# Coefficients, down-weight mean, ternary pieces and one normalisation moved within a gated FFN kernel

### What is the reference?

```python
def act_quant(x):
    scale = 127.0 / jnp.clip(jnp.max(jnp.abs(x), axis=-1, keepdims=True), 1e-05, None)
    return jnp.clip(jnp.round(x * scale), -128.0, 127.0) / scale
def weight_quant(w):
    scale = 1.0 / jnp.clip(jnp.mean(jnp.abs(w)), 1e-05, None)
    return jnp.clip(jnp.round(w * scale), -1.0, 1.0) / scale
scale = cond @ norm_w.T + 1.0
ms = jnp.mean(x * x, axis=-1, keepdims=True)
h = x * (scale[:, None, :] * jax.lax.rsqrt(ms + EPS))
u = h @ up_w.T
val, gate = jnp.split(u, 2, axis=-1)
h = val * jax.nn.gelu(gate, approximate=False)
hq = act_quant(h); wq = weight_quant(down_w)   # straight-through terms cancel
y = hq @ wq.T + x
```

### What does the change do?

The coefficients `c_rest` for batches 1 to 7 are made in step 14 of batch 0 (`c_later`) and not after its last value. The down-weight mean (TensorE's sum over partitions and VectorE's `down_mean`) is made in and right after step 15 of batch 0, and not in step 0 of batch 1. The clip of piece i moves from step 1+i to i of batch 1, its rounding from the start of VectorE's step 2+i to the end of step 1+i; its transpose and copy stay in step 2+i. The loads of pieces 0 and 1 are issued ahead of the wait for the stores and of the loads of slots 4 to 6. The normalisation of x of batch 1 goes from VectorE to ScalarE (in step 5 of batch 0); later batches keep it on VectorE. The semaphore of the stores becomes one for each ring position.

```diff
--- before.py
+++ after.py
@@ -95,8 +95,9 @@
     PIECES = 2 * KT
     PC = FF // 2
     DW_SUM = {2 * i: i for i in range(PIECES)}
-    DW_CLIP = {1 + i: i for i in range(PIECES)}
-    DW_TERN = {2 + i: i for i in range(PIECES)}
+    DW_CLIP = {i: i for i in range(PIECES)}
+    DW_TERN = {1 + i: i for i in range(PIECES)}
+    DW_T = {2 + i: i for i in range(PIECES)}
 
     x_v = x.rearrange("b (t p) d -> b p t d", p=P)
     out_v = out.rearrange("b (t p) d -> b p t d", p=P)
@@ -272,7 +273,7 @@
         wT_psum = sem("wT_psum")
         whi_ready = sem("whi_ready")
         wlo_ready = sem("wlo_ready")
-        w_stored = sem("w_stored")
+        w_stored = [sem(f"w_stored{i}") for i in range(RING)]
         w_in = [sem(f"w_in{i}") for i in range(RING)]
         c_ready = sem("c_ready")
         dw_loaded = [sem(f"dw_loaded{i}") for i in range(2)]
@@ -330,7 +331,7 @@
 
             def store_slot(s):
                 sp.wait_ge(wlo_ready, NC * (s + 1))
-                sp.dma_start(scratch[s - KEPT], wslots[:, slot_of(s), :]).then_inc(w_stored, 16)
+                sp.dma_start(scratch[s - KEPT], wslots[:, slot_of(s), :]).then_inc(w_stored[(s - KEPT) % RING], 16)
 
             def load_slot(b, s):
 
@@ -407,11 +408,12 @@
                     load_dw(s // 2 + 2, s // 2 + 2)
                 if s >= KEPT:
                     store_slot(s)
-            sp.wait_ge(w_stored, 16 * (FT - KEPT))
+            load_dw(0, PIECES)
+            load_dw(1, PIECES + 1)
+            for i in range(RING):
+                sp.wait_ge(w_stored[i], 16 * LOADS)
             for s in range(4, 7):
                 load_slot(1, s)
-            load_dw(0, PIECES)
-            load_dw(1, PIECES + 1)
             batch(1, first=True)
             with sp.Fori(2, LAST) as b:
                 batch(b)
@@ -560,7 +562,7 @@
                 at = NC * p + c
                 act.wait_ge(wT_psum, at + 1)
                 if p >= KEPT + RING and c == 0:
-                    act.wait_ge(w_stored, 16 * (p - KEPT - RING + 1))
+                    act.wait_ge(w_stored[(p - KEPT) % RING], 16 * ((p - KEPT) // RING))
                     act.wait_ge(gate_psum, p - RING + 1)
                 act.activation(w_part(p, 0, blk, n), WB[at % 3][:, 0:n * KP * P], ACT.Copy).then_inc(whi_ready, 1)
 
@@ -601,6 +603,11 @@
                 act.wait_ge(qe_magic, (i + 1) // 2)
                 act.activation(q_of(LAST, i), h_tiles(LAST, 2 * PAIR_ORDER[i], 2), ACT.Copy, bias=-MAGIC)\
                     .then_inc(qe_ready_act, 1)
+
+            def normalise(b):
+                act.wait_ge(rstd_ready, b + 1)
+                for t in range(TT):
+                    act.activation(xin[:, t, :], xin[:, t, :], ACT.Copy, scale=rstd[:, t:t + 1]).then_inc(xn_ready, 1)
 
             def x_ahead(b, s):
                 if s in SQUARES_AT:
@@ -621,8 +628,8 @@
                     gelu_second(of, before)
                     if not final:
                         x_ahead(b + 1, s)
-                    if first and s in DW_TERN:
-                        i = DW_TERN[s]
+                    if first and s in DW_T:
+                        i = DW_T[s]
                         act.wait_ge(dT_psum, i + 1)
                         act.activation(*dw_out(i), ACT.Copy).then_inc(dT_ready, 1)
 
@@ -653,6 +660,8 @@
                     gelu_second(0, s - 1)
                 if s + 1 < FT:
                     w_high(s + 1, 2)
+                if s == NORMALISE_AT:
+                    normalise(1)
                 x_ahead(1, s)
                 if s in DW_SUM:
                     i = DW_SUM[s]
@@ -737,6 +746,13 @@
                 dve.tensor_scalar(c_all[:, VC * p:VC * p + VG], c_w[:, pair], c_b[:, 0:1], None, ALU.mult)\
                    .then_inc(c_ready, 1)
 
+            def c_later():
+                c_rest = c_all[:, FT * VC:B * FT * VC].rearrange("p (b n v) -> p b n v", b=LAST, v=VC)
+                for v, of in enumerate((0, 1, 1)):
+                    dve.tensor_tensor(c_rest[:, :, :, v],
+                                      c_w[:, of:FT * VG:VG].unsqueeze(1).to_broadcast([P, LAST, FT]),
+                                      c_b[:, 1:B].unsqueeze(2).to_broadcast([P, LAST, FT]), ALU.mult).then_inc(c_ready, 1)
+
             def value(b, s):
 
                 n = FT * b + (s + 1)
@@ -833,8 +849,6 @@
 
             def batch(b, first=False, final=False):
                 for s in range(FT):
-                    if first and s == 0:
-                        down_mean()
                     if s == 1:
                         quant_scale(b - 1)
                         if first:
@@ -847,8 +861,6 @@
                             normalise(b + 1)
                         if s in XLO_AT:
                             x_low(b + 1, *divmod(XLO_AT[s], 2), XLO_AT[s] + 1)
-                    if first and s in DW_TERN:
-                        down_round(DW_TERN[s])
                     if 0 <= s - QUANT_FROM < PAIRS:
                         q_scale(b - 1, s - QUANT_FROM)
                         q_round(b - 1, s - QUANT_FROM)
@@ -859,6 +871,8 @@
                     hidden(of, before)
                     value(b, s)
                     largest(of, before)
+                    if first and s in DW_TERN:
+                        down_round(DW_TERN[s])
 
             for i in range(2):
                 dve.memset(dq[:, i:i + 1], 0.0).then_inc(ystage_free[i], 16)
@@ -909,9 +923,10 @@
                     rms(1)
                 if s == REFINE_AT:
                     refine(1)
-                    normalise(1)
                 if s in XLO_AT:
                     x_low(1, *divmod(XLO_AT[s], 2), XLO_AT[s] + 1)
+                if s == FT - 2:
+                    c_later()
                 if s + 1 < FT:
                     w_low(s + 1, 0)
                     c_first(s + 1)
@@ -922,13 +937,8 @@
                 if s + 1 < FT:
                     w_low(s + 1, 2)
                     w_low(s + 1, 3)
+            down_mean()
             value(0, FT - 1)
-            c_rest = c_all[:, FT * VC:B * FT * VC].rearrange("p (b n v) -> p b n v", b=LAST, v=VC)
-            for v, of in enumerate((0, 1, 1)):
-                dve.tensor_tensor(c_rest[:, :, :, v],
-                                  c_w[:, of:FT * VG:VG].unsqueeze(1).to_broadcast([P, LAST, FT]),
-                                  c_b[:, 1:B].unsqueeze(2).to_broadcast([P, LAST, FT]), ALU.mult).then_inc(c_ready, 1)
-            dve.wait_ge(c_ready, FT + VC)
             batch(1, first=True)
             with dve.Fori(2, LAST) as b:
                 batch(b)
@@ -1061,10 +1071,6 @@
                     if s >= KEPT:
                         pe.wait_ge(w_in[(s - KEPT) % RING], b * (16 * LOADS) + 16 * ((s - KEPT) // RING + 1 - LOADS))
                     p1(b, s)
-                    if first and s == 0:
-                        pe.wait_ge(dw_sums, PIECES)
-                        pe.wait_ge(xf_ready, 2 * KT)
-                        pe.matmul(X[:, 0:PIECES], ones[:, :], dwsum[:, :], start=True, stop=True).then_inc(dw_total_psum, 1)
                     p5(b, s)
                     p4(of, before)
                     if s == 1:
@@ -1074,8 +1080,8 @@
                     p6(b, s)
                     if not final and s in XT_AT:
                         transpose_x(b + 1, XT_AT[s])
-                    if first and s in DW_TERN:
-                        transpose_dw(DW_TERN[s])
+                    if first and s in DW_T:
+                        transpose_dw(DW_T[s])
                     p3(b, s)
                     p2(b, s)
                     if s == 1:
@@ -1112,6 +1118,10 @@
                 p5(0, s)
                 if s + 1 < FT:
                     transpose_w(s + 1, 0)
+                else:
+                    pe.wait_ge(dw_sums, PIECES)
+                    pe.wait_ge(xf_ready, 2 * KT)
+                    pe.matmul(X[:, 0:PIECES], ones[:, :], dwsum[:, :], start=True, stop=True).then_inc(dw_total_psum, 1)
                 if s > 0:
                     p4(0, s - 1)
                 if s == 0:
```

### Where does the old version spend its time?

How to read it: one execution, slowest core, us unless ns; L and a number is a source line. 1 busy time by engine, 2 the same in 40 slices (tenths; PEclk the granted TensorE clock), 3 DMA queues, 4 the chain that set the end, 5 groups by cost and what they waited for, 6 DMA issues and landing times.

```text
span 824.0 us, 17515 instructions
## 1 busy us (share of the span) xinstructions
PE 768.8 (93%) x6385; PEld 633.7 (77%) x6385; DVE 618.7 (75%) x894; ACT 426.1 (52%) x993; POOL 251.8 (31%) x313
## 2 busy tenths in 40 slices
PE   4788887897999999999999999999999999999987
PEld 3676676786777898689878897789868887888853
DVE  5978797689944896479855896479756994589577
ACT  4675556564643655355543664365535654445523
POOL 4575677164421232112321232123211223111100
PEclk9898999999999999999999999999999999999999
DMA  4535562664545255453457154534555255505512
GB/s 166 204 123 166 175 232 112 227 246 142 202 140 194 93 180 198 135 178 120 148 185 233 47 181 156 185 121 167 174 168 178 89 178 185 185 23 203 186 52 77
DMA packets 34507, 130.88 MB, mean 159 GB/s; under 512 B 3224, under 2 KB 3744, under 8 KB 34464
## 3 DMA queue, kind: packets, MB, share of 16 engines
q1 hardware_dynamic: 34448, 130.30, 46.9%
q10 hardware_dynamic: 16, 0.00, 0.0%
HBM read 110.89 MB, written 19.40 MB: 158 GB/s over the span
## 4 chain that ended last, share of the span: by engine, by line
PE 72%; DVE 5%; POOL 2%; DMA 2%; issue 1%; ACT 1%; SPq 0%; DVEq 0%; POOLq 0%
PE A L993 11%; PE A L996 11%; PE A L995 11%; PE Y L1045 11%; PE B L996 8%; PE B L993 8%; PE B L995 8%; DVE h L785 1%; DMA dwb<-in_L_cond_down_w_dram 1%; PE X L961 1%; DVE wst L832 1%; PE X L1033 1%; DVE q L790 0%; DVE h L800 0%; DVE mpart L764 0%
## 5 line engine op out<-in xcount | busy, mean ns | idle before, releaser
L993 PE MATMUL A<-xT,wslots 128*128 (+1 forms) x1024 | 281.4, 275 | 17.1 <-ACT snapC L569 9.6
L996 PE MATMUL A<-xT,wslots 128*128 (+1 forms) x1024 | 281.4, 275 | 0.0
L995 PE MATMUL A<-xT,wslots 128*128 (+1 forms) x1024 | 281.2, 275 | 0.0
L473 POOL TENSOR_TENSOR snapC<-snapC 128x256 f32<-128x256 f32 x128 | 101.6, 794 | 487.2 <-ACT snapC L569 486.9
L993 PE MATMUL B<-xT,wslots 128*128 (+1 forms) x768 | 211.3, 275 | 0.0
L995 PE MATMUL B<-xT,wslots 128*128 (+1 forms) x768 | 211.3, 275 | 0.0
L996 PE MATMUL B<-xT,wslots 128*128 (+1 forms) x768 | 211.1, 275 | 0.0
L751 DVE SCALAR_TENSOR_TENSOR h<-h,c_all,g 128x512 f32<-128x512 f32 (+1 forms) x128 | 108.2, 845 | 117.9 <-ACT g L592 117.2
L993 PEld LDWEIGHTS A<-xT,wslots 128*128 128x128 f16 x1024 | 100.8, 98 | 33.2 <-ACT snapC L569 11.5
L995 PEld LDWEIGHTS A<-xT,wslots 128*128 128x128 f16 x1024 | 101.0, 99 | 14.9
L996 PEld LDWEIGHTS A<-xT,wslots 128*128 128x128 f16 x1024 | 100.9, 99 | 12.4
(11 more groups left out here) (127 smaller groups left out, 916.1 us busy)
## 6 DMA issues: line engine op xcount, KB each, us to landing
wslots<-w_scratch SPq DMA_DIRECT2D x84, 896.0 KB, 4.7
w_scratch<-wslots SPq DMA_DIRECT2D x12, 896.0 KB, 4.6
wst<-in_L_cond_up_w_dram SPq DMA_DIRECT2D x16, 512.0 KB, 6.1
xin<-in_x_dram SPq DMA_DIRECT2D x8, 1024.0 KB, 7.4
dwb<-in_L_cond_down_w_dram SPq DMA_DIRECT2D x16, 512.0 KB, 4.5
wst<-in_x_dram SPq DMA_DIRECT2D x28, 256.0 KB, 5.4
out_dram<-wst SPq DMA_DIRECT2D x28, 256.0 KB, 5.2
xin<-in_x_dram SPq DMA_DIRECT2D x4, 256.0 KB, 5.1
```

Of the source, the lines that this page charges most:

```text
L473: pool.tensor_tensor(snapC[:, s % 2, 0:H], snapC[:, s % 2, 0:H], snapC[:, s % 2, H:T], ALU.add)\
L993: pe.matmul(into, high, xh, start=(start and kp == 0), stop=False, skip_group_check=not start)
L995: pe.matmul(into, high, xl, start=False, stop=False, skip_group_check=not start)
L996: mm = pe.matmul(into, low, xh, start=False, stop=last, skip_group_check=not start)
```

### How fast was the old version?

| what | before |
|---|---|
| median of 3 runs | 827.36 us (827.24 to 827.97) |
| profiled execution | 825.76 us, span 824.0 us |
| TensorE busy over the span | 768.8 us (93%) |
| VectorE / ScalarE / GpSimd busy | 618.7 (75%) / 426.1 (52%) / 251.8 us (31%) |
| 146 to 159 us (end of batch 0, start of 1) | TensorE busy 10.39 of 13 us, VectorE 9.49 |
| 170 to 182 us | TensorE busy 10.31 of 12 us, VectorE 11.86 |
| 189 to 197 us | TensorE busy 5.21 of 8 us, VectorE 7.48, granted clock 0.79 |
| 260 to 360 us | TensorE busy 99.92 of 100 us, granted clock 1.00 |

### What was predicted before the run?

TensorE's matmuls were taken to bound steady batches, with gaps only in batch 0 and the first half of batch 1, where VectorE is nearly full. 2.5 + 2.5 + 2 = 7 us; 827.4 - 7 = 820.4 us, range 816.0 to 824.0.

### Faster or slower?

Run time stayed within half a per cent, down by 0.47%.

| what | before | changed |
|---|---|---|
| median, 11 runs each | 827.36 us (825.94 to 828.65) | 824.05 us (821.50 to 824.90) |
| profiled execution, span | 825.76 us, 824.0 us | 822.39 us, 820.6 us |
| ratio to before, 95% interval | | 0.9953 (0.9941 to 0.9964) |

A forecast was written before the change was run, and what follows sets the result against it.

The forecast's parts named there:

- The first term: End of batch 0: coefficients made one tile earlier end ScalarE's 4.7 us wait, whose late snapshot cost TensorE 2.5 us; gain 2.5 us.
- The third term: Batch 0: normalisation (2.67 us) moves from VectorE to idle ScalarE, ahead of low weight parts TensorE awaited 3.7 us; gain about 2 us.
- The second term: First half of batch 1: earlier rounding of down pieces cuts TensorE's 7.4 us of waits; gain 2.5 us net.
- The way to slower: Batch 1: GpSimd's early clip waits for loads ahead of the gate sum; six pieces cost 12 us, near 832 us; slower 0.04.

### Why was the prediction right, and which step of it was wrong?

The prediction was 820.4 us, 7 us faster, in a range of 816.0 to 824.0. The kernel became faster, by 3.9 us (ratio 0.9953, 0.9941 to 0.9964), little over half of the forecast. By the ratio the time is 0.9953 x 827.4 = 823.5 us, inside the range; the median of the runs, 824.05 us, lies 0.05 us above its upper end. The forecast was a sum of three terms: 2.5 us from ScalarE's wait for the coefficients, 2.5 us from TensorE's waits for the down pieces, and 2 us from the normalisation in batch 0.

**The main cause of the gain is that the normalisation of x of batch 1 left VectorE, and that ScalarE no longer waits for the coefficients.** With the normalisation alone put back on VectorE the kernel took 826.95 us, 0.9994 of the kernel before: this part is worth 3.4 us. With the coefficients alone made late again it took 826.72 us, 0.9988: 2.9 us. Together 6.3 us, more than the whole.

**The first term, 2.5 us from ScalarE's wait for the coefficients, held:** 2.9 us. The wait (4.7 us) is gone, and batch 1 starts 3.1 us earlier relative to tile 15. That the gain would be swallowed by a later load, a thought after the result, was wrong: the experiment shows it whole in the end time.

**The third term, "about 2 us" from the normalisation in batch 0, had the right mechanism and was too small:** 3.4 us. TensorE had waited 3.67 us for the low parts of the weights, then ran at a granted clock of 0.50 from 71 to 76 us, the lower of its two levels (1.2 of 2.4 GHz). In the changed kernel the clock stays at 1.00 from 60 to 80 us, and tiles 5 and 6 of batch 0 take 4.9 us less. The term counted VectorE's time and left out what the clock gives back. The Trainium skill, "TensorE: Matmul & The Clock Gate", Part 1, says that the default state is throttled and that activity releases the throttle; both levels and the fall behind a gap are in this trace.

**The second term failed: "I count 2.5 us net of the 7.4", the gain from clipping and rounding the down pieces earlier.** With clip and rounding both put back, the kernel was not slower but faster: 821.0 us on average over 12 runs, against 823.2 over 17 of the changed kernel. The reordering costs 2.2 us (1.2 to 3.2) where 2.5 of gain were counted. The sum of the parts as measured is 3.4 + 2.9 - 2.2 = 4.1 us, against 3.9 for the whole. Each part is known to about 1 us, so it is luck that the two agree so closely; and no run undid alone the earlier mean, the earlier loads of pieces 0 and 1 or the new semaphores of the stores, which may hold a microsecond either way. The prediction did name why little could come of the earlier rounding: no work leaves VectorE in batch 1, and waits would reappear in tiles 6 and 7. The trace bears that out. VectorE works 23.1 of 24 us from 182 to 206 us before and after; TensorE's gaps ahead of the transposes, 4.27, 2.10 and 1.02 us before (tiles 5, 7 and 9), became 2.88 and 3.19 us (tiles 6 and 7), behind the normalisation and the 3.73 us maximum. But the prediction still booked a part of the wait as gain, on the ground that the fourth rounding came ahead of 3.4 us of other work (187.61 to 191.04 us). That work then stood ahead of the next rounding.

**That the time came out at the edge of the range is partly luck.** The second term was off by 4.7 us; the other two came out 0.4 and 1.4 us larger than counted and made up for some of it.

**The way to slower that the prediction named was seen, in part.** It was that GpSimd's early clip would wait for its load and hold the gate sum behind it, about 2 us in each of six pieces, and end near 832 us. The clip did wait for its loads, 25.0 us in seven waits, ahead of the gate sum. But this held ScalarE's Gelu only 3.8 us in the changed kernel, against 1.2 us before. With only the clip put back the load waits vanish and the time stays at 0.9946; with only the rounding put back it is 0.9957. The cost of about 2 us goes only when both are put back, and which instruction carries it stays open: single profiles scatter by as much as is looked for.

**What the prediction didn't see is the load of x for batch 2.** It is requested behind four slot loads and lands 13.8 us later, at 168.8 us; batch 1 now starts 6.1 us earlier, but x lands only 4.5 us earlier. ScalarE waits 2.7 us for it (1.9 before), TensorE then 2.34 us for ScalarE (1.69 before), and runs at a granted clock of 0.50 from 172 to 174 us. With x requested ahead of the slot loads this gap goes in the trace, but in the execution profiled, the slowest of six, a wait for the gate sum takes its place, and the time is 0.9938 (0.9925 to 0.9951), not distinct from the changed kernel. With x early and the pieces put back as well the one profile keeps its lead through batch 1, and the kernel took 819.75 us (5 runs); that is the fastest here, but not by more than the scatter over the kernel with the pieces put back alone.

### What carries over to other kernels?

Where an engine is full over a stretch, moving one of its operations ahead of another moves the wait and doesn't remove it; count as gain only what leaves that engine or fills an idle time of it, as the normalisation did on ScalarE. An operation moved a tile earlier needs its load a tile earlier too, or its engine waits ahead of work that others need, as GpSimd did for 25 us; here that alone could not be shown to cost time. When a change has several parts, undo each alone: here two parts of 3 us each hid a third that costs 2.

### What was not expected of the hardware?

The same instructions take two courses. From tile 9 to tile 13 of batch 0 the kernels with the new normalisation took 35.4 us in two profiles (in the first of the changed kernel 98.40 to 133.84 us) and 37.0 to 37.1 in the other seven (96.98 to 133.99 in the first with the pieces put back), though nothing differs there. The kernel before and the one with the normalisation put back took 35.4 us too. So most profiles lose in these tiles 1.6 us of the 4.9 that tiles 5 and 6 had earned, which would fit the 3.4 us of the times; what sets the course stays open. It may be one reason why the changed kernel's 11 runs lie between 821.5 and 824.9 us, and a profile of one execution can't settle 2 us.

The length of a gap alone does not tell what the clock does behind it. A gap of 1.69 us of TensorE in tile 3 of batch 1 left the granted clock at 1.00 before the change (1.00 from 168 to 182 us); one of 2.34 us at the same place was followed by 0.50 from 172 to 174 us after it:

```profile
172.00:173.00 1.00, 1.00 (x6) 0.75 (x5) 0.95 (x1) 0.13 (x1) 0.92 (x2) 0.50 0.91 295
173.00:174.00 1.00, 1.00 (x7) 0.70 (x5) 0.00 (x0) 0.35 (x1) 0.77 (x2) 0.50 0.91 350
```

In the changed kernel a longer gap, the 2.88 us ahead of the transpose at 192.86 us, was followed by 1.00 from 193 to 196 us, and the 3.19 us ahead of the one at 201.69 us by 0.50 from 202 to 205 us.
